# Copying the projection banks out of PSUM from slot 4 on instead of slot 8, with every engine's order rewritten

## The diff under test

`copy_bank` is done for slots 4 to 15 in place of 8 to 15, so `norm_bank` of slots 4 to 7 reads SBUF too, and `project_bank` of slots 5 to 8 waits for square and copy in place of the norm. The copy lies behind `z_pair` in `emb`, in place of the start of tile 1's part of `emb`. The sequences of ScalarE, VectorE and TensorE are in another order; the calls are otherwise the same, but for the keep-busy matmuls, which are 9 calls in both and stand in other places.

```diff
-COPIED_FROM = 8
+COPIED_FROM = 4
-        p_copy = emb[:, 1].rearrange("p c h d -> p (c h d)")[:, 0:HALF * SPB * PR].rearrange("p (h n) -> p h n", h=HALF)
+        p_copy = emb[:].rearrange("p i c h d -> p (i c h d)")[:, ZK * PAIR * P:ZK * PAIR * P + HALF * SPB * PR].rearrange(
+            "p (h n) -> p h n", h=HALF)
```

More of the change, by code:

```diff
@@ L615, in _ @@
             std_dense()
+            copy_emb(0)
+            copy_gram()
             take_dense_1(0)
             take_dense_1(1)
-            copy_emb(0)
-            copy_gram()
+            copy_emb(1)
             std_u(0)
+            scale_dense()
+            std_u(1)
             take_dense_1(2)
+            copy_emb(2)
             copy_mix(0)
-            copy_emb(1)
-            copy_emb(2)
-            std_u(1)
             square_bank(0)
+            std_u(2)
             std_bank(0)
+            copy_mix(1)
+            copy_emb(3)
             take_dense_1(3)
[L629 to L635, removed]
             square_bank(1)
             std_bank(1)
+            scale_wl(0)
+            copy_mix(2)
+            std_u(3)
             copy_z(0)
-            copy_mix(2)
             square_bank(2)
+            scale_wl(1)
             copy_emb(4)
-            scale_wl(2)
+            std_bank(2)
+            std_u(4)
             copy_emb(5)
             copy_z(1)
-            std_bank(2)
             copy_mix(3)
-            std_u(4)
             square_bank(3)
+            scale_wl(2)
+            copy_mix(4)
             copy_emb(6)
@@ L651, in _ @@
             std_bank(3)
-            scale_wl(3)
[L653 to L660, removed]
+            copy_z(2)
+            copy_mix(5)
+            square_bank(4)
+            copy_bank(4)
+            copy_emb(7)
+            std_bank(4)
+            copy_z(3)
+            std_u(6)
+            square_bank(5)
+            scale_wl(3)
+            copy_bank(5)
+            copy_mix(6)
             std_u(7)
-            square_bank(5)
             scale_wl(4)
+            copy_z(4)
             std_bank(5)
-            copy_mix(6)
-            copy_z(4)
+            copy_mix(7)
+            square_bank(6)
+            copy_bank(6)
             copy_emb(8)
-            square_bank(6)
             std_bank(6)
+            square_bank(7)
             copy_z(5)
-            copy_mix(7)
             std_u(8)
-            square_bank(7)
+            std_bank(7)
+            copy_bank(7)
             copy_emb(9)
+            copy_mix(8)
+            copy_z(6)
             std_out(0)
-            std_bank(7)
-            copy_z(6)
-            copy_mix(8)
+            square_bank(8)
+            copy_emb(10)
             std_u(9)
             copy_z(7)
-            copy_emb(10)
             copy_bank(8)
-            square_bank(8)
             copy_mix(9)
@@ L686, in _ @@
             std_bank(8)
-            scale_z(0)
             square_bank(9)
+            copy_mix(10)
             copy_emb(11)
-            copy_mix(10)
             copy_bank(9)
             std_bank(9)
-            copy_z(8)
-            std_out(1)
+            scale_z(0)
+            copy_bank(10)
             std_u(11)
             square_bank(10)
-            copy_bank(10)
+            std_bank(10)
             copy_emb(12)
-            std_bank(10)
+            copy_z(8)
             copy_mix(11)
-            scale_z(1)
-            square_bank(11)
+            std_out(1)
+            copy_z(9)
             std_u(12)
             copy_bank(11)
-            copy_z(9)
+            square_bank(11)
+            copy_emb(13)
+            copy_mix(12)
+            scale_z(1)
+            std_u(13)
+            square_bank(12)
             std_bank(11)
-            copy_mix(12)
-            copy_emb(13)
             copy_z(10)
-            square_bank(12)
             copy_bank(12)
+            copy_emb(14)
+            std_bank(12)
+            copy_mix(13)
+            copy_z(11)
             relu_pair(0)
[L713 to L716, removed]
-            relu_pair(1)
[L718 to L723, removed]
+            copy_emb(15)
+            std_u(14)
+            square_bank(13)
+            copy_bank(13)
+            copy_mix(14)
+            copy_emb(16)
+            relu_pair(1)
             std_bank(13)
-            copy_mix(14)
             copy_z(12)
-            copy_emb(16)
             std_u(15)
-            copy_y_pair()
             square_bank(14)
             copy_bank(14)
+            relu_2_pair()
             std_bank(14)
@@ L1017, in _ @@
             take_sc()
-            place_wsi(1)
+            weigh_u(1)
+            scale_ws()
+            sum_dense()
             scale_rows(0)
-            dense_norm()
-            place_wsi(2)
+            sum_u(1)
             split_bias()
-            weigh_u(1)
-            sum_u(1)
             scale_rows(1)
+            weigh_u(2)
             sum_bank(0)
+            sum_u(2)
             place_x(0)
+            scale_rows(2)
             norm_bank(0)
-            weigh_u(2)
-            sum_u(2)
@@ L1031, in _ @@
-            scale_rows(2)
+            sum_bank(1)
+            weigh_u(3)
+            norm_bank(1)
             place_wsi(3)
-            weigh_u(3)
-            sum_dense()
             sum_u(3)
[L1036 to L1039, removed]
             scale_rows(3)
             copy_z(0)
+            clear_pads()
             sum_bank(2)
             weigh_u(4)
-            place_x(1)
+            take_sums()
             sum_u(4)
@@ L1046, in _ @@
             norm_bank(2)
+            weigh_u(5)
             copy_z(1)
-            weigh_u(5)
             scale_rows(4)
+            sum_bank(3)
             sum_u(5)
-            sum_bank(3)
+            scale_rows(5)
             norm_bank(3)
-            scale_rows(5)
             weigh_u(6)
             copy_z(2)
+            place_x(1)
             sum_u(6)
+            take_dense_sum()
             sum_bank(4)
-            place_x(2)
             norm_bank(4)
+            scale_rows(6)
@@ L1060, in _ @@
+            copy_z(3)
+            take_const()
             weigh_u(7)
             sum_u(7)
-            copy_z(3)
-            scale_rows(6)
+            copy_z(4)
+            scale_rows(7)
             sum_bank(5)
-            scale_rows(7)
             norm_bank(5)
-            copy_z(4)
-            take_const()
             sum_bank(6)
+            norm_bank(6)
+            place_x(2)
             weigh_u(8)
-            norm_bank(6)
+            sum_u(8)
+            sum_bank(7)
+            scale_rows(8)
@@ L1090, in _ @@
             sum_bank(9)
+            norm_bank(9)
             weigh_u(11)
             sum_u(11)
[L1093 to L1096, removed]
             scale_rows(11)
             sum_bank(10)
+            copy_z(8)
+            norm_bank(10)
+            count_out(1)
+            weigh_u(12)
             copy_z(9)
-            norm_bank(10)
-            weigh_u(12)
+            norm_out(1)
             sum_u(12)
@@ L1104, in _ @@
             sum_bank(11)
-            add_dense_pair(0)
-            norm_bank(11)
             copy_z(10)
@@ L1109, in _ @@
             sum_u(13)
+            scale_rows(13)
+            norm_bank(11)
+            add_dense_pair(0)
             sum_bank(12)
-            scale_rows(13)
-            copy_z(11)
-            add_dense_pair(1)
             weigh_u(14)
+            place_x(3)
             sum_u(14)
             norm_bank(12)
+            copy_z(11)
             scale_rows(14)
+            weigh_u(15)
+            add_dense_pair(1)
+            sum_u(15)
             sum_bank(13)
-            weigh_u(15)
-            sum_u(15)
             norm_bank(13)
@@ L1123, in _ @@
             scale_rows(15)
+            sum_bank(14)
             weigh_u(16)
             sum_u(16)
-            sum_bank(14)
+            scale_rows(16)
             copy_z(13)
             norm_bank(14)
-            scale_rows(16)
+            sum_bank(15)
+            copy_z(14)
+            norm_bank(15)
+            sum_bank(16)
+            norm_bank(16)
             count_out(2)
             norm_out(2)
[L1132 to L1136, removed]
             copy_z(15)
@@ L1428, in _ @@
             dense_1(0)
+            project_dense()
             turn_ws()
-            project_dense()
+            sum_gram()
             turn_pairs(0)
-            sum_gram()
+            embed(0)
             dense_1(1)
-            embed(0)
+            turn_pairs(1)
+            turn_dense()
+            embed(1)
+            sum_dense()
             dense_1(2)
+            turn_pairs(2)
             mix_bank(0)
[L1437 to L1440, removed]
+            embed(2)
@@ L1441, in _ @@
             project_bank(0)
             dense_1(3)
-            embed(2)
             mix_bank(1)
             turn_pairs(3)
+            mix_bank(2)
+            project_bank(1)
             embed(3)
-            sum_dense()
             fold_sums()
-            project_bank(1)
-            mix_bank(2)
```

(83 more changed lines are left out.)

30 lines of the change are left out of this document (14 added, 16 removed).

## What the kernel has to compute

```python
x = layer_norm(dense_t @ Wd.T, gd, bd)
y = layer_norm(jnp.einsum('bnd,ed->bne', sparse_t, Ws), gs, bs)   # 26 gathered rows
y = jnp.einsum('bne,pn->bep', y, Wsi)
y = layer_norm(y, gsi, bsi)                                       # 32 items of 128
T = jnp.concatenate([x[:, None, :], y.swapaxes(1, 2)], axis=1)
Z = jnp.einsum('bnd,bmd->bnm', T, T)
out = layer_norm(Z[:, TRIL_I, TRIL_J] @ Wl.T, gl, bl)[:, :384]
h = relu(concat([out, r_dense_t]) @ W_top1 + b_top1)
h = relu(h @ W_top2 + b_top2)
y = h @ W_top3
```

## Baseline

| | |
|---|---|
| median of 3 runs | 178.25 us (178.07 to 178.46) |
| the profiled execution | 178.26 us, span 176.4 us |
| busy share: PE / DVE / ACT / POOL | 83% / 65% / 51% / 58% |
| chain that ended last, largest | POOL emb L445 53%, issue 18%, PE 18% |
| gathers begun in 50 to 104 us | 44, mean 945 ns |
| gathers begun in 104 to 137 us | 25, mean 1028 ns |
| start of the last gather on POOL | 135.25 us |
| `z_step(14)`, `z_step(15)`, `z_step(16)` start on PE | 150.42, 153.63, 154.46 us |
| PE's idle time before `z_step(15)` and `z_step(16)` | 1.11 and 0.38 us |
| `interact(3)` starts on PE | 160.96 us |
| granted clock, mean | 0.961; 0.74 in 20 to 40 us, 0.91 in 40 to 60, 1.00 from 60 on |

### Its profile

The page is one execution under the profiler, slowest core; times in us unless marked ns, Lnnn a source line. Parts: engine busy times, 40 slices in busy tenths (PEclk is TensorE's granted clock), DMA queues, the critical chain, the costliest instruction groups (busy, mean ns, idle before and its releaser), DMA issues.

```text
span 176.4 us, 4513 instructions
## 1 busy us (share of the span) xinstructions
PE 146.4 (83%) x1777; PEld 95.8 (54%) x1777; DVE 113.8 (65%) x242; ACT 90.4 (51%) x188; POOL 101.8 (58%) x108
## 2 busy tenths in 40 slices
PE   0197662797998987979998989999999999686994
PEld 0054351245463856746647656478777665573683
DVE  1706797128556598897588798698758596931310
ACT  3003330244165837485647877479936984931142
POOL 2777777777777777777777777777777000000000
PEclk9999997559998799999999999999999999999999
DMA  5712554314333111113110231111111200021000
GB/s 165 303 30 55 137 120 80 96 46 135 88 89 84 33 25 33 31 43 85 29 30 22 51 81 33 23 26 24 33 26 41 63 4 0 4 48 31 0 0 0
DMA packets 6624, 9.92 MB, mean 56 GB/s; under 512 B 2659, under 2 KB 3379, under 8 KB 6502
## 3 DMA queue, kind: packets, MB, share of 16 engines
q1 hardware_dynamic: 3226, 6.16, 12.1%
q0 software_dynamic: 3328, 3.41, 8.8%
q10 hardware_dynamic: 50, 0.06, 0.2%
HBM read 8.32 MB, written 0.00 MB: 47 GB/s over the span
## 4 chain that ended last, share of the span: by engine, by line
POOL 53%; issue 18%; PE 18%; DMA 4%; DVE 3%; SPq 1%; ACT 1%; POOLq 1%; DVEq 0%
POOL emb L445 53%; PE ps_t L1308 3%; PE ps_m L1308 2%; PE ps_m L1393 2%; PE ps_j L1232 2%; PE ps_p L1258 2%; DMA z_qp<-z_rows 1%; DMA emb<-in_tables,row_index 1%; SPq L431 1%; DMA rows_sb<-in_rows_at 1%; PE ps_u L1217 1%; DVE z_rows L952 1%; PE ps_p L1352 1%; POOLq L124 1%; PE ps_z L1276 1%
## 5 line engine op out<-in xcount | busy, mean ns | idle before, releaser
L445 POOL DMA_INDIRECT emb<-in_tables,row_index x104 | 101.6, 976 | 34.2 <-issue 31.4
L920 DVE TENSOR_REDUCE p_var<-sq_p 128x32 f32<-128x1024 f32 (+1 forms) x17 | 19.6, 1154 | 8.6 <-ACT sq_p L499 8.3
L1232 PE MATMUL ps_j<-wsi_c,rows_n 128*128 128x192 f32 (+4 forms) x130 | 21.4, 307 | 2.4 <-DVE rows_n L910 2.4
L508 ACT ACTIVATE z_rows<-ps_z,consts_sb 32x264 f32<-32x264 f32 (+1 forms) x47 | 21.9, 466 | 2.4 <-PE ps_z L1276 1.9
L1232 PEld LDWEIGHTS ps_j<-wsi_c,rows_n 128*128 128x128 f32 x130 | 19.4, 190 | 6.4 <-DVE rows_n L910 4.8
L499 ACT ACTIVATE sq_p<-ps_p 128x1024 f32<-128x1024 f32 (+1 forms) x16 | 16.0, 1001 | 9.2 <-PE ps_p L1258 9.0
L1258 PE MATMUL ps_p<-mix,ws_g 64*128 64x512 f32 (+1 forms) x64 | 18.8, 666 | 0.0
L1217 PE MATMUL ps_u<-gram,emb_t 64*128 64x64 f32 x208 | 15.3, 280 | 3.7 <-ACT gram L458 1.5
L1217 PEld LDWEIGHTS ps_u<-gram,emb_t 64*128 64x128 f32 x208 | 13.3, 189 | 9.0 <-ACT emb_t L477 5.6
L890 DVE TENSOR_TENSOR prod<-ps_u,emb 128x384 f32<-128x384 f32 (+3 forms) x17 | 9.6, 564 | 9.3 <-PE ps_u L1217 9.0
L1276 PE MATMUL ps_z<-items 128*32 128x33 f32 x992 | 13.5, 202 | 2.1 <-ACT z_rows L508 1.1
(11 more groups left out here) (163 smaller groups left out, 199.4 us busy)
## 6 DMA issues: line engine op xcount, KB each, us to landing
emb<-in_tables,row_index POOLq DMA_INDIRECT x104, 2.5
w_sb<-in_w SPq DMA_DIRECT2D x3, 256.0 KB
consts_sb<-in_consts SPq DMA_DIRECT2D x1, 663.0 KB, 4.2
dense_wd<-in_dense SPq DMA_DIRECT2D x1, 640.0 KB, 5.3
w_sb<-in_w SPq DMA_DIRECT2D x1, 512.0 KB, 6.4
w_sb<-in_w SPq DMA_DIRECT2D x4, 128.0 KB
wl_sb<-in_wl_slots SPq DMA_DIRECT2D x1, 320.0 KB
z_qp<-z_rows SPq DMA_DIRECT2D x4, 80.0 KB
```

Of the source, the lines that this page charges most:

```text
L445: pool.indirect_dma_start(out=emb[:, i, c, h, :], out_offset=None, in_=tables, in_offset=bass.IndirectOffsetOnAxis(ap=row_index[:, at:at + ...
L508: last = nc.scalar.activation(into, came, ACT.Copy, scale=rows_scale)
L920: nc.vector.tensor_reduce(p_var[:, s % 2, 0:HALF * n].rearrange("p (h s) -> p h s", h=HALF), sq_p[:, :, squares(s)].rearrange("p h (s q) - ...
L1232: mm = nc.tensor.matmul(out[:, o0:o0 + nb, :], rows_n[:, i % 2, c].rearrange("p h d -> p (h d)"), wsi_c[:, SPC * c + b0:SPC * c + b0 + nb, :],
```

## Measured

Slower: a run takes 2.3% more time than it did.

The kernel after takes 182.09 us (181.47 to 183.82) beside 178.36 us for the kernel before: a ratio of 1.023, 95% interval 1.0134 to 1.0326. It is slower; whether by more than 2% the interval leaves open. An execution can fall into a slower state, so ratios and intervals here compare the fast executions alone, while medians and ranges take in all. The profiled execution took 182.67 us, with a span of 180.8 us beside 176.4 us: 4.4 us more to find in the traces.

The account below looks back on a forecast made before the run. Gathers were taken to set the pace up to 130 us, then dense TensorE work to z_step(14) and the tail. 1.2 + 2.2 - 1.0 = 2.4 us at most, taken as 2.0, gave 180.2 us, range 178.3 to 181.8.

Parts of the forecast that it names:

- the sign: Whole kernel: slower by over 0.2% at chance 0.78, within 0.2% at 0.08, faster by over 0.2% at 0.14.
- Early release of the banks: Projections, 60 to 75 us: earlier banks for slots 5 to 8 remove TensorE waits of 0.6 to 0.9 us, only to await gathers.
- Longer gathers: Four more slots normalised from the SBUF copy: about 0.3 us each, the last tile's gathers some 1.2 us later.
- TensorE's work behind the gathers: From slot 14's last transposition TensorE is dense; reordering puts 2.4 us more work behind its gather, about 2.2 without overlap.
- 1.2 + 2.2 - 1.0: Sum of later gathers, more TensorE work behind slot 14's gather, and time returned at the end: 2.4 us at most.
- The gain at the end: Tail: interact(2) fills TensorE's idle 1.11 + 0.38 us, turn_out(2) and a filler leave the path; 1.0 us returned after VectorE's normalisation.
- The discount: At the final sum: as some gather delay may hide, 2.0 us is taken in place of 2.4 at most.

## Looking back

### Why the change is slower, and why the prediction was right on the sign and short on the size

**The cause.** Two things make the change slower. First, VectorE reads the projections of four more slots (groups of 32 samples) from an SBUF copy, which lengthens the gathers that GpSimd issues beside it; with the old orders and only the four copies added the kernel took 180.09 us beside 178.52 us, 1.0% more (0.5 to 1.6%). Second, the new order of the last seven slots keeps TensorE work back behind gathers; with the old head, no added copies and only that tail the kernel took 180.70 us, 1.2% more (0.1 to 2.3%). 1.0101 x 1.0122 is 1.0224, and the whole change measured 1.023; the intervals are too wide for this to show that the two simply add up. The reordered head is not part of it: with the new head, the copies and the old tail it was 0.9% (0.4 to 1.4%). In the traces, where interact(3), the last tile's linear layer, starts 4.40 us later with the whole change, it starts 1.32 us later with all but the new tail.

**Early release of the banks: the wait was misread.** The prediction said that the change removes TensorE waits of 0.6 to 0.9 us at projections between 60 and 75 us, and that time won there can only be spent waiting for gathers. The waits are these; TensorE's fourth, fifth and sixth projection in the kernel before:

```profile
63.73 0.39 PE L1253 MATMUL ps_p<-sc_parts,bs_parts 9*128 9x512 bf16 x2 [0.64 <-DVE items L939]
...
69.72 0.39 PE L1253 MATMUL ps_p<-sc_parts,bs_parts 9*128 9x512 bf16 x2 [0.94 <-DVE items L939]
...
75.70 0.39 PE L1253 MATMUL ps_p<-sc_parts,bs_parts 9*128 9x512 bf16 x2
```

They belong to slots 3 and 4, whose projections wait for the norm of slots 2 and 3, which no copy replaces. At slots 5 to 8, where the change replaces the norm by square and copy, the kernel before didn't wait. With only the copies added the waits stayed, 0.63 and 0.96 us. In the kernel after they are gone by the new order (0.3 us is left of 2.3, and 0.8 us of waits for the copy are new). The new order needs the copies: without them the kernel took 199.11 us, as TensorE then waited 11.8 us for normalised items. That time won ahead goes into waiting for gathers is borne out: behind 50 us TensorE waited 0.25 us for them in the kernel before and 5.4 us in the kernel after. The gathers set the pace up to 129.6 us in the kernel before and up to 140.5 us in the kernel after.

**Longer gathers: right in kind, close in size.** The prediction took 0.3 us for each of four slots, 1.2 us in all. The four were stretched by 0.3 to 0.4 us each (0.945 us to between 1.28 and 1.37). Between 50 and 104 us the gathers lost 1.9 us against the kernel before, as a fifth and a sixth were stretched a little; behind 104 us they lost less than there (1006 ns on average in place of 1028), so that the last gather started 1.29 us later. Against the new tail without the copies it came 2.1 us later (136.54 and 134.43 us). That VectorE's reading does it, and not ScalarE's copying, was shown with the copies made and the bank still read from PSUM: the gathers between 50 and 104 us averaged 944 ns, against 985 with the copy read. The Trainium skill, in "SBUF — State Buffer", section "Who interferes with whom", says that a VectorE instruction with two SBUF inputs contends with a GpSimd instruction that reads SBUF, and that one with at most one SBUF input, outside the modes that use both port pairs, doesn't. The trace agrees: the normalisation from the copy has both inputs in SBUF, the one from PSUM has one. The Trainium skill, in "SBUF — State Buffer", section "SBUF: two separate sides", says that of such a pair the one that starts first holds the shared ports for its whole instruction and the other is fully blocked. The traces agree with this too, but for the first 0.13 us: each of the 64 gathers lengthened behind 50 us, in all eight traces, was lengthened by what was left, when it began, of a VectorE instruction with both inputs in SBUF, less 0.13 us (within 0.02 us). In the kernel after the normalisation's first instruction of 0.69 us began at 74.39 us; the gather at 74.55 us found 0.53 us of it left and lost 0.40. Behind 50 us a gather took 1.43 us at most in place of 0.945.

**TensorE's work behind the gathers: right in kind, too small.** The prediction's step was that from slot 14's last transposition on TensorE works without a pause, so that only the 2.2 us which the new order moves behind it count. This step failed. Between the end of that transposition and the end of the block (z_step(14) in the old order, interact(2) behind it in the new) TensorE took 25.27 us in place of 21.27, that is 4.0 us more. 0.35 and 0.79 us of it are waits for the gathers of slots 15 and 16, which the old order didn't have; the other 0.6 us or so are small gaps that are not put down to a cause. With the new tail alone, on the old head and without the added copies, the same stretch took 24.33 us, still 3.1 us more, so it is not only the late gathers. At slot 14's gather, the one the prediction counted from, the kernel after didn't wait at all: the transposition ended 1.60 us later than in the kernel before. In the prediction's own terms 1.2 + 2.2 - 1.0 became 1.60 + 4.00 - 1.20 = 4.40 us. The last gather took 3.96 us from issue to landing; the one that the kernel before waited for at slot 14 had taken 2.40. It was issued at 136.54 us, and the first of the DMAs that regroup tile 2's products for interact(2) at 136.62 us. That the two meet doesn't by itself explain the 3.96 us: with only the new tail the last gather was issued at 134.43 us and the regrouping at 134.51 us, and the gather landed after 2.7 us. The better mark to count from was the last gather, not the one at which TensorE happened to wait before: behind the last transposition lie layer_2_pair (3.72 us) and z_step(12) (0.93 us), which the old order had done before it. From there the sum closes: 1.12 us later at the last transposition, 4.48 us more work behind it, 1.20 us given back, 4.40 us in all at interact(3), and the same 15.44 us after that.

**The gain at the end: right.** 1.0 us was expected from interact(2) as a filler, less what VectorE needs there; 1.20 came. What the prediction didn't see is what it costs: interact(2) alone moved behind z_step(14), with the steps around it, made the old kernel take 183.37 us, 2.2% more, since its old place, ahead of mix_bank(16), had filled a wait of 3.26 us for VectorE, and behind that wait the granted clock averaged 0.69 over 11 us. In the kernel after no such wait is left, and layer_2_pair stands right ahead of mix_bank(15) where it was not before; that the one explains the other is read from the order, not tested alone.

**The discount was wrong.** The terms gave 2.4 us "at most" and the prediction took 2.0, as if some delay might hide. In the kernel after, TensorE waited for the last gather, and from there to the end of interact(2), 140.9 to 156.7 us, it was busy without a gap, so no delay was hidden. By the medians the loss is 3.7 us, above the range; the profiled execution, at 182.67 us, is 1.2 us slower than two of the other three, so about 1 us of the 4.4 us read here is not in every execution.

**The low clock explains little, if anything.** The kernel after shows a granted clock of 0.50, the lower of TensorE's two levels (1.2 GHz), from 60 to 66 us; the kernel before shows 0.57 from 56 to 60 us. Behind it TensorE waits again for gathers, 1.51 us at 105 us and 0.95 us at 123 us, so that loss was absorbed in this execution. The new head with the copies and the old tail also dips, to 0.72 from 60 to 66 us, and took only 0.9% more. It isn't excluded that the clock explains some of the spread from 181.47 to 183.82 us.

**Together the two came to more in the traces.** The new tail moved the start of interact(3) by 1.56 us on the old head, and by 3.08 us on the new head with its stretched gathers (162.28 to 165.36 us). The last transposition shows where. The new tail has less work ahead of it: on early gathers it brings the transposition forward from 139.51 to 137.88 us, on late ones only from 140.88 to 140.63, where it waits 0.79 us for the last gather. With the 2.7 us to landing of the run with the new tail alone that gather would have landed at 139.2 us, before TensorE was ready for it at 139.84, so by this estimate its slow landing in this one execution is the whole wait. Why it took 3.96 us stays open; a landing of about 4 us now and then is not new, as behind 125 us the kernel before has one of 4.2 us beside a median of 2.5. The product of the two ratios, 1.0224 beside 1.023, gives no sign of such an excess.

### What to carry to other kernels

When a serial stream of transfers sets the pace, order the other engines so that as little work as possible waits behind its last item, and count a reordering from that last item: what moved across it here cost its full 4.4 us, and of the work taken away ahead of it only 1.6 us came back, with early gathers. Before you count a wait as removed, check which step it belongs to; the two waits here belonged to slots that the change didn't touch. An operation that leaves PSUM early isn't free if its reader's second input now comes from SBUF beside GpSimd's gathers, 0.3 to 0.4 us each here. Before you move a long matmul block, ask which wait it fills where it stands; here the block of 4.5 us filled one of 3.26 us.

### What the runs showed of the hardware that was not expected

A GpSimd gather took 0.94 to 0.95 us beside VectorE reading PSUM, and up to 1.43 us beside VectorE normalising from the SBUF copy; ScalarE copying PSUM to SBUF for 1.01 us left it at 0.94 us. What counts is which of the two begins first: a gather that began more than 0.05 us after a VectorE instruction with two SBUF inputs lost the rest of that instruction less 0.13 us, and one that began first lost nothing (at 90.89 us in the kernel after, 0.01 us ahead of such an instruction of 0.71 us, it took 0.94 us). Five that began within 0.05 us behind one lost nothing either; there the VectorE instruction took 0.04 to 0.08 us longer than its like. Pauses of 3 to 5 us in TensorE's work, three of them within 30 us, went with a granted clock of 0.57 over 80 to 100 us, and the same 1777 matmuls were busy 13.1 us longer than in the kernel before (159.5 and 146.4 us), so that 12 us of waits went with a kernel 20 us slower; one pause of 3.26 us at 144 us was followed by a clock of 0.69 over 11 us.
